# Attention output: reciprocal of the softmax sums per sequence on VectorE, scaling on GpSimd, copies on ScalarE

## The edit

The bank `t1` is no longer read by VectorE in each step. ScalarE copies the 4 x 4 x 9 elements per row of each step (`take_tokens`) into `o_sb`, which holds a whole sequence; once per sequence VectorE takes 64 reciprocals per row from SBUF (`reciprocals`), and GpSimd multiplies 512 elements per row into `o_tok` (`scale_tokens`), between its causal selects. TensorE's transpose to channels waits for GpSimd. At the end, the last sequence's reciprocals, scaling and channels are put over the first six experts of the second feed-forward.

```diff
-        o_rcp = sb("o_rcp", [P, C, HG])
+        o_sb, o_rcp = sb("o_sb", [P, C, H, VW]), sb("o_rcp", [P, C, H])
+        RECIPROCALS_AT = 3
 # TensorE
             def to_channels(half, par):
-                pe.wait_ge(out_taken, 6 * (2 * half + par) + 5)
+                pe.wait_ge(scaled, 2 * half + par + 1)
                 transposes(t1, o_tok).then_inc(out_psum, 1)
...
-                     (lambda: to_tokens(*last_seq, STEPS - 1), lambda: to_channels(*last_seq), lambda: output(*last_seq)))
+                     (lambda: to_tokens(*last_seq, STEPS - 1), lambda: None, lambda: None, lambda: to_channels(*last_seq),
+                      lambda: None, lambda: output(*last_seq)))
 # ScalarE
+            def take_tokens(half, par, t):
+                w = 2 * half + par
+                act.wait_ge(out_psum, 6 * w + t + 1)
+                if t == 0:
+                    act.wait_ge(scaled, w)
+                    settled(act)
+                nc.scalar.copy(o_sb[:, :, HG * t:HG * (t + 1), :],
+                               t1[:, :].rearrange("p (c h v) -> p c h v", c=C, h=HG)[:, :, :, 0:VW]).then_inc(out_taken, 1)
...
                     if exists(*here):
                         exponential(*here, k)
+                    if k == TOKENS_AT[t] and exists(*out_of):
+                        take_tokens(*out_of)
...
-            ffn_head(1, 0, (lambda: None, lambda: take_channels(*last_seq)))
-            ffn_body(1, 0, 0, True, False)
+            ffn_head(1, 0, (lambda: take_tokens(*last_seq, STEPS - 1),))
+            ffn_body(1, 0, 0, True, False, {3: lambda: take_channels(*last_seq)})
 # VectorE
-            def normalised(half, par, t):
+            def reciprocals(half, par):
                 w = 2 * half + par
-                o = t1[:, :].rearrange("p (c h v) -> p c h v", c=C, h=HG)
-                dve.wait_ge(out_psum, 6 * w + t + 1)
-                nc.vector.reciprocal(o_rcp[:], o[:, :, :, DH]).then_inc(rcp_done, 1)
-                dve.wait_ge(rcp_done, STEPS * w + t + 1)
-                nc.vector.tensor_tensor(o_tok[:, :, HG * DH * t:HG * DH * (t + 1)].rearrange("p c (h d) -> p c h d", h=HG),
-                                        o[:, :, :, 0:DH],
-                                        o_rcp[:].rearrange("p c (h o) -> p c h o", o=1).to_broadcast([P, C, HG, DH]),
-                                        ALU.mult).then_inc(out_taken, 1)
+                dve.wait_ge(out_taken, 6 * w + 5)
+                dve.wait_ge(scaled, w)
+                settled(dve)
+                nc.vector.reciprocal(o_rcp[:], o_sb[:, :, :, DH]).then_inc(rcp_done, 1)
...
-                    if k == TOKENS_AT[t] and exists(*out_of):
-                        normalised(*out_of)
+                    if k == RECIPROCALS_AT and t == 1 and exists(*out_of):
+                        reciprocals(*out_of[:2])
...
-            normalised(*last_seq, STEPS - 1)
-            ffn_step(1, 0, 0, True, False, (lambda: None, lambda: add_output(*last_seq)))
+            ffn_step(1, 0, 0, True, False, (lambda: reciprocals(*last_seq), lambda: None, lambda: None, lambda: None,
+                                            lambda: None, lambda: add_output(*last_seq)))
 # GpSimd
+            def scale_tokens(half, par):
+                w = 2 * half + par
+                pool.wait_ge(rcp_done, w + 1)
+                settled(pool)
+                nc.gpsimd.tensor_tensor(o_tok[:].rearrange("p c (h d) -> p c h d", h=H), o_sb[:, :, :, 0:DH],
+                                        o_rcp[:].rearrange("p c (h o) -> p c h o", o=1).to_broadcast([P, C, H, DH]),
+                                        ALU.mult).then_inc(scaled, 1)
...
                     causal_select(banks[:, 0:2 * T].rearrange("p (h t) -> p h t", h=2)[:, :, 0:P])
+                    if pair == 0 and t == 1 and exists(*out_of):
+                        scale_tokens(*out_of[:2])
...
             window(B // 2 - 1, 1, last=True)
+            scale_tokens(B // 2 - 1, 1)
```

More of the change, by code:

```diff
@@ L158, in build @@
         pv_psum, pv_taken = sem("pv_psum"), sem("pv_taken")
-        out_psum, out_taken, rcp_done = sem("out_psum"), sem("out_taken"), sem("rcp_done")
+        out_psum, out_taken, rcp_done, scaled = sem("out_psum"), sem("out_taken"), sem("rcp_done"), sem("scaled")
         stored = sem("stored")
@@ L723, in ffn_head, with ffn_body @@
                     beside[1]()
-            def ffn_body(f, g, par, has_next, has_qkv):
+            def ffn_body(f, g, par, has_next, has_qkv, beside={}):
                 s = ffn[f]
@@ L728, in ffn_body @@
                     relu(f, g, e)
+                    if e in beside:
+                        beside[e]()
                     if e == 3:
@@ L1230, in split_maxima @@
                 nc.gpsimd.tensor_tensor(parts[:, 2], rest, parts[:, 1], ALU.subtract).then_inc(max_split, 1)
+            def scale_tokens(half, par):
[5 more added lines that the diff above has]
+                                        ALU.mult).then_inc(scaled, 1)
             def select(half, par, t):
+                out_of = moved(half, par, t, -2)
                 for pair in range(2):
```

## The program it belongs to

```python
x = x + 0.5 * ffn(layernorm(x))        # top 2 of 8 experts, 128 -> 128 -> 128, relu
x = x + attention(layernorm(x))
x = x + 0.5 * ffn(layernorm(x))

def attention(x):
    q, k, v = split(x @ Wqkv.T); q, k = rotary(q), rotary(k)
    scores = einsum('bhqd,bhkd->bhqk', q, k) / sqrt(8)
    attn = softmax(where(causal, scores, -inf))
    return einsum('bhqk,bhkd->bhqd', attn, v) @ Wo.T
```

## Baseline

| | us |
|---|---|
| median of three runs | 573.32 (570.92 to 576.74) |
| the profiled execution, its own time | 571.39 |
| its span in the trace | 568.9 |
| busy: TensorE | 532.5 (94%) |
| busy: VectorE | 500.3 (88%) |
| busy: ScalarE | 367.0 (65%) |
| busy: GpSimd | 241.8 (43%) |

### One profiled run, no edit

How to read it: one execution, slowest core, us unless ns; L and a number is a source line. 1 busy time by engine, 2 the same in 40 slices (tenths; PEclk the granted TensorE clock), 3 DMA queues, 4 the chain that set the end, 5 groups by cost and what they waited for, 6 DMA issues and landing times.

```text
span 568.9 us, 15103 instructions
## 1 busy us (share of the span) xinstructions
PE 532.5 (94%) x4191; PEld 332.1 (58%) x4191; DVE 500.3 (88%) x2220; ACT 367.0 (65%) x709; POOL 241.8 (43%) x494
## 2 busy tenths in 40 slices
PE   6999999999999999999989998998989999999996
PEld 3888888888853233333333333333323588888886
DVE  4899999998999999999999998999992388888876
ACT  3665567556532687777787776778778555555552
POOL 1217645764556555445454544545454311111100
PEclk8999999999999899999999998999999999999999
DMA  9600122043261222111221121111000000000001
GB/s 245 145 2 19 38 55 56 9 131 83 57 118 50 58 58 59 56 50 43 59 58 41 46 57 46 40 57 30 2 4 3 1 1 20 20 19 18 19 19 37
DMA packets 24963, 27.46 MB, mean 48 GB/s; under 512 B 6224, under 2 KB 20560, under 8 KB 24784
## 3 DMA queue, kind: packets, MB, share of 16 engines
q1 hardware_dynamic: 22544, 25.78, 17.3%
q10 hardware_dynamic: 2368, 1.12, 0.7%
HBM read 18.10 MB, written 8.39 MB: 47 GB/s over the span
## 4 chain that ended last, share of the span: by engine, by line
PE 62%; DVE 17%; issue 8%; ACT 4%; POOL 3%; ACTq 0%; DVEq 0%; POOLq 0%
PE bank L382 15%; PE bank L546 11%; DVE bank L1065 8%; PE bank L483 7%; PE bank L475 6%; PE bank L364 5%; PE bank L366 4%; PE bank L365 4%; DVE row_max L1065 4%; PE bank L556 3%; PE bank L337 2%; PE bank L566 1%; ACT prob L807 1%; DVE x L975 1%; DVE acc L975 1%
## 5 line engine op out<-in xcount | busy, mean ns | idle before, releaser
L1065 DVE CUSTOM_DVE_ANT_0 bank<-bank,mask 128x512 f32<-128x512 f32 (+3 forms) x512 | 233.9, 523 | 6.4 <-PE bank L475 6.1
L807 ACT ACTIVATE prob<-bank 128x512 f32<-128x512 f32 x320 | 181.4, 603 | 61.8 <-PE bank L483 59.1
L1213 POOL TENSOR_SCALAR_AFFINE_SELECT prob<-prob 128x256 f32<-128x256 f32 x256 | 101.2, 408 | 117.8 <-ACT prob L807 116.2
L475 PE MATMUL bank<-kst,qst 61*128 61x512 bf16 (+3 forms) x512 | 112.1, 305 | 18.7 <-DVE row_max L1065 18.1
L975 DVE SCALAR_TENSOR_TENSOR acc<-bank,weight,acc 128x128 f32<-128x128 f32 x384 | 111.2, 343 | 16.2 <-PE bank L382 13.4
L483 PE MATMUL bank<-qst,kst 64*128 64x512 bf16 (+3 forms) x512 | 106.6, 303 | 2.3 <-ACT prob L807 1.6
L382 PEld LDWEIGHTS bank<-w,hidden 128*128 128x128 f32 x768 | 100.0, 192 | 9.9 <-issue 2.2
L714 ACT ACTIVATE hidden<-bank,b 128x512 f32<-128x512 f32 x96 | 66.3, 690 | 57.5 <-PE bank L366 57.5
L382 PE MATMUL bank<-w,hidden 128*128 128x128 f32 x768 | 102.4, 276 | 0.4 <-DVE acc L975 0.4
L546 PE MATMUL bank<-prob,v_win 128*9 128x512 f32 (+3 forms) x1024 | 93.2, 438 | 2.4 <-ACT xt_a L819 2.4
L483 PEld LDWEIGHTS bank<-qst,kst 64*128 64x128 bf16 x512 | 36.4, 94 | 82.3 <-ACT prob L807 65.2
(11 more groups left out here) (108 smaller groups left out, 715.5 us busy)
## 6 DMA issues: line engine op xcount, KB each, us to landing
qk_parts_dram<-qk_parts SPq DMA_DIRECT2D x48, 128.0 KB, 2.3
qst<-qk_parts_dram SPq DMA_DIRECT2D x64, 64.0 KB
kst<-qk_parts_dram SPq DMA_DIRECT2D x32, 96.0 KB
kst<-qk_parts_dram SPq DMA_DIRECT2D x32, 64.0 KB
qst<-qk_parts_dram SPq DMA_DIRECT2D x64, 32.0 KB
out<-x SPq DMA_DIRECT2D x8, 256.0 KB, 2.3
kst<-qk_parts_dram SPq DMA_DIRECT2D x32, 32.0 KB
x<-in_x SPq DMA_DIRECT2D x2, 256.0 KB, 4.0
```

What stands on the lines that cost most here:

```text
L475: yield nc.tensor.matmul(sm[S_USES[k]][:, col:col + width], qst[par][rows, h, i * P:(i + 1) * P], kst[par][rows, h, 0:width], start=True, ...
L807: nc.scalar.activation(prob[t % 2][:, k * T:(k + 1) * T], st[ST_USES[k]][:, :], ACT.Exp, scale=SCALE).then_inc(st_taken, 1)
L1065: last = nc.vector.tensor_tensor_reduce(out=scores, in0=scores, in1=mask[:, T - width:T], scale=1.0, scalar=NEG, op0=ALU.add, op1=ALU.max, ...
L1213: nc.gpsimd.affine_select(out=out, in_=out, compare_op=ALU.is_ge, fill=0.0, base=0, pattern=pattern, channel_multiplier=-1).then_inc(causa ...
```

## Forecast, written ahead of the run

VectorE was taken to bound the attention: 14.6 us removed less 2.1 us added relieves it of 12.5 us; 70% counts, 8.8 us, less about 1 us at the hand-over, net 7.8 us: 565.5 us, range 559 to 574.

## Measured

Run time went up by 2.2%.

The changed kernel took 584.89 us (median of four runs, 582.75 to 589.05) against 572.33 us (570.92 to 576.74, four runs) before: a ratio of 1.0215, 95% interval 1.0128 to 1.0302. It is slower by 12.6 us, where 7.8 us less were forecast. The profiled execution took 586.75 us, its span is 584.4 us.

The account below looks back on a forecast made before the run.

Parts of the forecast that it names:

- VectorE sets the pace of the attention, so 70% of the time taken from it comes off the kernel: Attention stage: VectorE, busy 213.7 of 220 us, is relieved of 12.5 us, of which 70%, 8.8 us, counts as gain.
- The pair: VectorE's reciprocal and multiply in each attention step: 0.52 us among the maxima, 28 of 32 counted, 14.6 us saved.
- The reciprocal of 64 takes 300 ns: VectorE, once per sequence in the attention: 250 ns plus 48 elements at 1.04 ns, seven of them, 2.1 us added.
- ScalarE's copy takes some 0.3 us and fits: Each attention step: ScalarE copies 144 columns in some 0.3 us, on 6.24 us busy per step, off the path.
- The slower end that was feared: ScalarE's copy waits for four transposes before the next exponential; steps lose 0.97, gain 0.45 us: 588 us; 0.11 for slower by over 1%.
- GpSimd's multiply goes into an engine with idle time and is not on the path: Attention, once per sequence: multiply of 512 elements, like the 1.29 us subtraction, on an engine idle half the time; no cost.
- The hand-over to the last feed-forward loses about 1 us: End of the attention: VectorE's next shift stands behind GpSimd's multiply, about 1 us lost.

## Afterwards

### Why the prediction was wrong

**The main cause of the slower kernel is one that the prediction didn't see: GpSimd's loop grew from 257 to 261 instructions, and at that place in the code it halts for 5 to 6 us at each of its two branches back.** The prediction put GpSimd's new work at nothing, as it falls into an engine that is idle for half of the time. With nothing but four idle semaphore increments put into GpSimd's loop of the kernel before, that kernel took 582.5 us in place of 573.2 us (ratio 1.0104 to 1.0191), with the same two halts at the same two steps. With four increments taken out of the loop of the changed kernel it took 575.69 us, with the loop written out 575.52 us, and the halts were gone; neither can be told from the kernel before (intervals of the ratio 0.9992 to 1.0077 and 0.9998 to 1.0082). In the trace a halt is GpSimd idle for 5.78 us without a releaser, TensorE waiting for 4.12 us for the split maxima behind it, and nine more packets on a queue that carries instructions (43 for 34, three of them in the middle of the first halt). With the two halts the four steps at and behind them took 39.2 us, 32.9 us before: 6.3 us.

That it is the fetching of code is read from those packets and from where the loop may lie. With the instructions of GpSimd's program counted from its beginning, a loop over places 194 to 454 halts; 194 to 450, 198 to 454 and 190 to 450 do not (the last two in one execution each). It halts, then, when it begins ahead of one boundary in the code, which lies within places 195 to 198, and reaches another, which lies within places 451 to 454. The Trainium skill, "Runtime: NRT & Kernel Launch", section "Instruction fetch mechanics", says that the instruction memory of most engines is refilled in blocks of 16 KiB, 256 instructions, that it holds two of them, and that a taken branch to a target outside them waits for a DMA. The four placements agree with it: 257 instructions can't touch three such blocks, and of the two loops of 261 only one can, wherever the blocks begin; it is the one at 194 that halts. The four increments in GpSimd's loop alone brought such packets too, 44 for 34; which instructions they carry is not in the traces.

Step by step:

- *VectorE sets the pace of the attention, so 70% of the time taken from it comes off the kernel: wrong.* This is the step on which the forecast gain rested. VectorE was busy for 213.7 of 220 us, and that was read as a bound on all of its work. With the reciprocal and the multiply of every step simply left out, and nothing added to other engines, the kernel took 572.53 us against 573.2 us (ratio 0.9931 to 1.0014), where 70% of the 14.6 us given back would be 10.2 us. The pair was priced rightly, 0.52 us a step, but it stood in a hole: at that point of each step TensorE makes four transposes and the first product with the values, and gives VectorE no new scores meanwhile. The timelines of the same place of a step show it, before and after. Before:

```profile
281.53 0.66 PE L556 MATMUL bank<-ident,xt_a 128*128 128x128 f32 x4
...
282.12 1.05 PE L546 MATMUL bank<-prob,v_win 128*9 128x512 f32 x8
...
282.94 0.25 DVE L1074 RECIPROCAL o_rcp<-bank 128x16 f32<-128x16 f32 x1
...
283.10 0.39 PE L475 MATMUL bank<-kst,qst 61*128 61x256 bf16 x2
283.23 0.29 DVE L1076 TENSOR_TENSOR o_tok<-bank,o_rcp 128x128 f32<-128x128 f32 x1
...
283.68 0.43 DVE L1065 CUSTOM_DVE_ANT_0 bank<-bank,mask 128x256 f32<-128x256 f32 x1 [0.15 <-PE bank L475]
```

After:

```profile
255.00 0.66 PE L557 MATMUL bank<-ident,xt_a 128*128 128x128 f32 x4
...
255.59 1.04 PE L547 MATMUL bank<-prob,v_win 128*9 128x512 f32 x8
...
256.17 0.60 DVE L1081 CUSTOM_DVE_ANT_0 bank<-bank,mask 128x384 f32<-128x384 f32 x1
...
256.57 0.39 PE L476 MATMUL bank<-kst,qst 61*128 61x256 bf16 x2
...
257.14 0.43 DVE L1081 CUSTOM_DVE_ANT_0 bank<-bank,mask 128x256 f32<-128x256 f32 x1 [0.32 <-PE bank L476]
```

  From the transposes to the next scores TensorE takes 1.57 us in both (281.53 to 283.10, 255.00 to 256.57), and VectorE's next maximum starts 2.15 and 2.14 us after the transposes, with the pair or without. The wait of 0.15 us before the change is one of only two in the 27 steps from 206 to 413 us; in the others the pair just filled the hole. With the pair alone left out, VectorE waits 0.24 to 0.60 us for TensorE at this place in each of 27 steps. In 26 of the 27 of either kernel the next maximum starts at nearly the same time behind the transposes: 1.53 us in one of the four steps of a sequence, and in the other three 2.14 to 2.25 us with the pair and 2.14 to 2.15 us without it; one step of either is later, 3.67 and 2.49 us. So leaving the pair out brings it forward by 0.1 us at most. TensorE does wait for VectorE, 0.4 us at a time, but further on in the step, in the run of maxima, and there nothing was taken away: 14.6 us of such waits in 220 us before, 15.3 us after, and 14.6 us with the pair alone left out.

- *The reciprocal of 64 takes 300 ns: mis-sized.* It took 546 ns, for 250 ns at 16 elements: (546 - 250)/48 = 6.2 ns for one more, not the 1.04 ns of the addition that it was worked out from. It was also put where it costs time: it stands among the maxima and not in the hole. In the kernel with the loop written out, TensorE's waits for VectorE's maxima come to 16.8 us in 220 us, against 14.6 us before and with the pair left out alone. The one step of a sequence in which the reciprocal stands takes 8.82 us there, against 8.50 us before and 8.40 us with the pair left out alone; the other three are as long as before within 0.03 us.

- *ScalarE's copy takes some 0.3 us and fits: right.* 305 ns each, and 0.6 us of idle time ahead of 25 of them. The slower end that was feared, ScalarE stopping in order for the transposes and losing 0.97 us a step, did not come. It was the strongest way to a slower kernel that the prediction had; the kernel became slower by one that it did not have. Without the halts four steps in a row took 32.64 us, 32.34 us before, and the 0.3 us are those of the reciprocal's step, while the copy stands in all four; leaving the pair out alone gained 0.12 us.

- *GpSimd's multiply goes into an engine with idle time and is not on the path: the time was right, the conclusion wrong.* It took 1.07 us once per sequence, and in 200 to 420 us no product of TensorE with the values is shown waiting for a select (1.6 us of waits there, as before, for ScalarE). What cost was the length that it gave the loop's code, and at the end its place ahead of TensorE's transpose to channels.

- *The hand-over to the last feed-forward loses about 1 us, since VectorE's shift stands behind GpSimd's multiply: right in size, another path.* From the last cast of the maxima to the end it is 137.7 us before, and 139.0 us with the change, with halts or without (1.3 us). VectorE's shift does wait 2.26 us for GpSimd, whose multiply stands ahead of the root. But TensorE waits for the multiply itself, 1.24 us at its transpose to channels, its only new wait in the 73 us from the end of the attention on:

```profile
469.47 1.07 POOL L1249 TENSOR_TENSOR o_tok<-o_sb,o_rcp 128x512 f32<-128x512 f32 x1 [8.14 <-DVE o_rcp L1091]
470.50 1.02 POOL L1149 TENSOR_TENSOR ln_f_rstd<-ln_f_var,minus_half 128x4 f32<-128x4 f32 x1
...
470.60 0.66 PE L338 MATMUL bank<-ident,o_tok 128*128 128x128 f32 x4 [1.24 <-POOL o_tok L1249]
...
471.55 0.16 DVE L915 SCALAR_TENSOR_TENSOR ln_f_shift<-ln_f_mv,ln_f_rstd 128x4 f32<-128x4 f32 x1 [2.26 <-POOL ln_f_rstd L1149]
```

By medians, the four increments alone cost 9.3 us (582.5 and 573.2 us), and the change without halts 2.3 to 2.5 us (575.52 and 575.69 us): some 11.7 us of the 12.6 us, whose interval is 7.3 to 17.3 us. In the two profiled executions compared here, the halts' steps make 6.3 us, the other steps 1.9 us and the end 1.3 us, 9.5 us in all; the 6.3 us are low, as the kernel before had a stretch at the lower clock (0.50 from 348 to 350 us) in one of those four steps. Of the profiled execution's 15.5 us another 6.05 us lie ahead of everything that the change touches: TensorE's granted clock was 0.50 from 170 to 180 us, 1.00 before. Two kernels with the change and no halts were behind by 1.9 and 0.9 us at that place, so it isn't laid to the change. Whether the changed kernel meets that low clock more often was not tried.

### What to carry to other kernels

A busy share of 97% doesn't make an engine the bound: look at what stands on each side of the work that you want to take away, and whether the engine waits right behind it for another's data; if it does, the work filled a wait, and leaving it out alone, as one experiment, prices the relief before anything is built around it. The same engine can be the bound a microsecond later, in a run of work that another engine waits for: what is added there is paid. Where an edit lengthens a loop's code, count its instructions (here 257 and 261 on GpSimd) and look in the trace at the head of each pass for idle time with no releaser, or one put down to work long done; writing the loop out, or four instructions less, took the halt away here. A few instructions on an idle engine are not free if another engine, in order, waits for what comes behind the branch.

### What the runs showed of the hardware that was not expected

- GpSimd's halt at a branch back: 5.3 to 5.8 us, decided by four instructions in 257, and by where in the code they lie (194 to 454 halts, 198 to 454 and 190 to 450 don't).
- VectorE's reciprocal from SBUF: 546 ns for 64 elements per row, 250 ns for 16 from PSUM; by these two, some 6 ns for each further element, if the memory makes no difference, which was not tried.
- GpSimd's multiply of 512 elements with a broadcast operand: 1.07 us, less than the 1.29 us of its subtraction of 512.
